# Four-layer graph kernel: the last row block's head sums with the transposed tile as the stationary operand, and a new order of steps

## What was changed

For the last row block of the second graph, each head's transposed tile is the stationary operand and the head's 32 value columns move, so that PSUM receives rows. The copy `pv3` and the transpose `pv3T` of that block are gone. The other seven row blocks keep `sum3`. Both lists of the order are replaced throughout.

```diff
+            if direct(b, c):
+                rows = None
+                for h in range(H3):
+                    rows = add("head3", b, (c, h), four[h], *scores, rows)
+            else:
+                summed = add("sum3", b, c, *four, *scores)
+                rows = add("pv3T", b, c, add("pv3", b, c, summed))
...
+def direct(b, c):
+
+    return b == BATCH - 1 and c == C - 1
...
+            def head3_step(b, part):
+                c, h = part
+                t, name = NUMBER[3, b, h, c], f"head3{c}"
+                if h == 0:
+                    gat_begin(b, name)
+                    for half in range(HALVES):
+                        pe.wait_ge(*gat_taken(b, f"h3{half}"))
+                at = slice(h * DC, (h + 1) * DC)
+                pe.wait_ge(*evacuated(t))
+                for q in range(C):
+                    ins = nc.tensor.matmul(gat_bank(b, name)[:, at], probsT[:, t % TURNED_DEEP, q, :], h3[b][:, q, at],
+                                           start=(q == 0), stop=(q == C - 1))
+                if h == H3 - 1:
+                    ins.then_inc(gat_done, 1)
```

More of the change, by code:

```diff
@@ L59 @@
     "relout": {TENSOR: 0.88}, "y1T": {TENSOR: 0.26}, "targets": {TENSOR: 0.48}, "targets3": {TENSOR: 0.48}, "wh": {TENSOR: 0.52},
-    "sum2": {TENSOR: 1.0}, "y2T": {TENSOR: 0.25}, "h3": {TENSOR: 0.55}, "sum3": {TENSOR: 1.02},
+    "sum2": {TENSOR: 1.0}, "y2T": {TENSOR: 0.25}, "h3": {TENSOR: 0.55}, "sum3": {TENSOR: 1.02}, "head3": {TENSOR: 0.95},
     "pv3T": {TENSOR: 0.12},
@@ L226, in all_needs @@
                 four.append(add("evac", b, tile, add("turn", b, tile, add("exp", b, tile, leaky))))
-            summed = add("sum3", b, c, *four, *scores)
-            rows = add("pv3T", b, c, add("pv3", b, c, summed))
+            if direct(b, c):
[5 more added lines that the diff above has]
+                rows = add("pv3T", b, c, add("pv3", b, c, summed))
             outs.append(add("pv3_out", b, c, rows, outs[-1] if outs else None))
@@ L303, in gat_opens @@
         return f"targets{n}", ("targets_out", n)
+    if stage == "head3":
+        return (f"head3{n[0]}", ("pv3_out", n[0])) if n[1] == 0 else None
     if stage in ("sum2", "sum3", "pv3T"):
@@ L332, in spare, with gat_closes @@
     return f"quad{tile[2] // G0}{tile[3]}"
+def gat_closes(stage, b, n):
+    if stage == "head3":
+        return f"head3{n[0]}" if n[1] == H3 - 1 else None
+    use = gat_opens(stage, b, n)
+    return use and use[0]
 def closes(stage, b, n):
@@ L349, in summed_in @@
         return ("sum", b, b * SUMS0 + SUM_ORDER[b].index((c // BLOCKS, h // G0, c)))
+    if layer == 3 and direct(b, c):
+        return "head3", b, (c, h)
     return ("sum2", b, c) if layer == 2 else ("sum3", b, c)
@@ L382 @@
 STARTS = [
[55 rows of a table removed]
[55 rows of a table added]
 ]
 ENGINES = (
-    "gvvvvtvtststsvtvtvtvstsvstsvstsvststtvstsvstsvstsvstvtstvstsvstsvstvvststtvstsvstsvstvvstststvstsvst"
-    "svstvvstvttvstsvstsvstsvstvtstvstsvstvvstsvststtvstvvstsvstsvstststvtstvvvgvgtstvtsttvvvgvvgvgsvsvtv"
-    "tstvvvgvgtstvtsttvvvgvvgvgsvsvvvvvttttttsttttttsttttttsttttttsttvvgvttvvgvvgtstststvtvsststvvsststvv"
-    "gvvsststvvsststvvgvtstvtstvtstststsvsstvvsstvvsstsvsstststvvsstsvsstvvsstvvsstvtstvvgvvsstsvsstvvsst"
-    "vvsstststvvsstsvsstsvsstvvsstvtstvvgvggvtsvsvtsvsvtvtvststvststvstvtvststtvststvststvststvstststvsts"
-    "tvststvststvststtvststvststvstvtvstststvststvststvstvtvststtvststvststvststvstvtstvstvtvststvststvst"
-    "vttvstvtvststvststvstststvtstvvvgvgtstststtvvvgvvgvgsvsvtvtstvvvgvgtstststtvvvgvvgvgsvsvvvvvttttttvt"
-    "tttttvttttttvttttttvttvvgvttvvgvvtstststvtvsstvtvvsstvtvvgvvsststvvsststvvgvtstvtstvttttsvsstvvsstvv"
-    "sstvvsstvtstvvsstvvsstvvsstvvsstvtstvvgvvsstvvsstvvsstvvsstvtstvvgvvsstvvsstvvsstsvsstststvvgv"
+    "gvvvvtstvtstsvtvtvtvstsvstsvstsvststtvstsvstsvstsvstststvstvvstsvstsvstvttvstsvstsvstsvstvtstvstsvst"
+    "svstsvstvttvstsvstvvstsvstststvstvvstsvstsvstvttvstvvstsvstvvstststvtstvvvgvgtststvttvvvgvvgvgsvsvtv"
+    "tstvvvgvgtstststtvvvgvvgvgsvsvvvvvttttttvttttttvttttttvttttttsttvvgvttvvgvvgtstststvtvsststvvsststvv"
+    "gvvsststvvsststvvgvtstvtstvtstststsvsstvvsstvvsstsvsstststvvsstsvsstvvsstvvsstststvvgvvsstsvsstvvsst"
+    "vvsstststvvsstsvsstvvsstvvsstvtstvvgvggvtsvsvtsvsvtvtvststvststvststvststtvstvtvststvststvstststvsts"
+    "tvststvststvststtvststvstvtvststvstststvststvststvststvststtvststvststvststvstststvststvststvststvst"
+    "vttvststvststvststvstststvtstvvvgvgtstststtvvvgvvgvgsvsvtvtstvvvgvgtstststtvvvgvvgvgsvsvvvvvttttttvt"
+    "tttttvttttttvttttttvttvvgvttvvgvvtstvtstvtvsstvtvvsstvtvvgvvsststvvsststvvgvtstvtstvttttsvsstvvsstvv"
+    "sstvvsstvtstvvsstvvsstvvsstvvsstvtstvvgvvsstvvsstvvsstvvsstvtstvvgvvsstsvsstvvsstsvsststtttvvgv"
 )
@@ L460 @@
 WORK, GAT = USES
+GAT_MADE = [(b, gat_closes(stage, b, n)) for engine, stage, b, n in PLANNED if engine == TENSOR and gat_closes(stage, b, n)]
 MADE = [(b, closes(stage, b, n)) for engine, stage, b, n in PLANNED if engine == TENSOR and closes(stage, b, n)]
@@ L612, in gat_made @@
         def gat_made(b, name):
-            return gat_done, GAT.index((b, name)) + 1
+            return gat_done, GAT_MADE.index((b, name)) + 1
         def gat_bank(b, name):
@@ L1088, in _ @@
                      "wh": wh_step, "sum2": sum2_step, "y2T": y2T_step, "h3": h3_step,
-                     "sum3": sum3_step, "pv3T": pv3T_step}
+                     "sum3": sum3_step, "head3": head3_step, "pv3T": pv3T_step}
             for stage, b, n in steps_of(TENSOR):
@@ L1507, in pv3_out_step @@
                 linked()
-                ps, read = gat_take(b, f"pv3T{c}")
+                rows_in = [f"{'head3' if direct(b, k) else 'pv3T'}{k}" for k in range(C)]
+                ps, read = gat_take(b, rows_in[c])
                 nc.vector.tensor_tensor(t_s[b][:, c].rearrange("p (h d) -> p h d", h=H3),
@@ L1519, in pv3_out_step @@
                 for k in range(C)[rows]:
-                    dve.wait_ge(*gat_taken(b, f"pv3T{k}"))
+                    dve.wait_ge(*gat_taken(b, rows_in[k]))
                 link(nc.vector.tensor_tensor(t_s[b][:, rows], t_s[b][:, rows], y2[b][:, rows], ALU.add))
```

## The computation

```python
h = (node_feats @ W.T + b).reshape(Bb, Nn, Hh, Cc)          # 512 nodes, 4 heads, 32 columns
l_src = jnp.einsum('bihc,hc->bih', h, a_src)
l_dst = jnp.einsum('bjhc,hc->bjh', h, a_dst)
logits = jax.nn.leaky_relu(l_src[:, :, None, :] + l_dst[:, None, :, :], ALPHA)
logits = jnp.where(adj_matrix[..., None] == 1, logits, NEG_INF)
probs = jax.nn.softmax(logits, axis=2)
out = jnp.einsum('bijh,bjhc->bihc', probs, h)
...
x = _layernorm(x + _L3_gnn_ref(x, adj, L3_gnn_W, L3_gnn_b, L3_gnn_a), axis=-1)
```

## Baseline

| what | before |
|---|---|
| time, median of 3 (lowest to highest) | 201.64 us (201.59 to 202.03) |
| the profiled execution: its time / its span | 201.15 us / 199.3 us |
| busy TensorE, VectorE, ScalarE, GpSimd | 89%, 85%, 78%, 24% |
| busy in 180 to 190 us: TensorE, VectorE, ScalarE | 7.52, 9.55, 10.00 us |
| busy in 190 to 199.3 us: TensorE, VectorE, ScalarE | 2.64, 6.20, 1.98 us |
| first norm of layer 3 written (L1424) | starts at 176.6 us |
| first and last store issued (L698) | 177.0 and 197.3 us |

### Its profile

The page is one execution under the profiler, slowest core; times in us unless marked ns, Lnnn a source line. Parts: engine busy times, 40 slices in busy tenths (PEclk is TensorE's granted clock), DMA queues, the critical chain, the costliest instruction groups (busy, mean ns, idle before and its releaser), DMA issues.

```text
span 199.3 us, 5243 instructions; the slowest of 8 cores (198.6 to 199.3 us)
## 1 busy us (share of the span) xinstructions
PE 177.4 (89%) x1787; PEld 130.4 (65%) x1787; DVE 170.0 (85%) x534; ACT 154.6 (78%) x321; POOL 47.2 (24%) x72
## 2 busy tenths in 40 slices
PE   6999999999999999999999998699998979367760
PEld 1546665777778888756697896464976858245530
DVE  0188999999898999995577999999998989999984
ACT  2159899989898988853565984079999999999950
POOL 7910099500201212130040143420020032000031
PEclk9999999999999999999999999999999999999995
DMA  4999812489500000000000000000000000000002
GB/s 115 188 172 177 236 53 89 101 141 213 180 2 3 0 3 0 5 2 3 0 2 3 0 0 5 0 0 3 2 0 5 0 3 0 0 26 7 0 3 79
DMA packets 7002, 9.07 MB, mean 46 GB/s; under 512 B 704, under 2 KB 5952, under 8 KB 6976
## 3 DMA queue, kind: packets, MB, share of 16 engines
q1 hardware_dynamic: 4352, 5.71, 11.7%
q0 software_dynamic: 2336, 2.63, 8.6%
q10 hardware_dynamic: 288, 0.39, 0.6%
HBM read 9.52 MB, written 1.31 MB: 54 GB/s over the span
## 4 chain that ended last, share of the span: by engine, by line
PE 63%; DVE 15%; issue 10%; ACT 8%; DMA 2%; POOL 1%; POOLq 0%; DVEq 0%; ACTq 0%
PE tr_ps L866 17%; PE work_ps L1002 10%; PE acc_ps L879 8%; PE work_ps L982 5%; PE scores_ps L911 4%; DVE masked L1340 4%; PE work_ps L971 3%; PE scores_ps L919 3%; DVE probsT L1346 2%; PE work_ps L834 2%; ACT probs L1140 2%; DMA xT_s<-xT_in 2%; DVE stats L1379 2%; ACT probs L1135 2%; ACT masked L1197 2%
## 5 line engine op out<-in xcount | busy, mean ns | idle before, releaser
L866 PE MATMUL tr_ps<-ident,probs 128*128 128x128 f32 x416 | 61.7, 279 | 8.6 <-ACT probs L1140 6.7
L866 PEld LDWEIGHTS tr_ps<-ident,probs 128*128 128x128 f32 x416 | 46.5, 141 | 27.0 <-ACT probs L1140 12.1
L1135 ACT ACTIVATE probs<-masked,negmax 128x512 f32<-128x512 f32 x64 | 44.0, 723 | 3.3 <-DVE negmax L1340 2.2
L765 POOL TENSOR_TENSOR rstd<-mv,half_neg 128x2 f32<-128x2 f32 x23 | 18.3, 796 | 104.9 <-DVE mv L1382 104.7
L1145 ACT ACTIVATE probsT<-tr_ps 128x512 f32<-128x512 f32 x64 | 36.9, 593 | 6.3 <-PE tr_ps L866 5.6
L1340 DVE CUSTOM_DVE_ANT_0 masked<-scores_ps,bias 128x512 f32<-128x512 f32 x46 | 30.6, 685 | 3.6 <-PE work_ps L911 1.2
L1346 DVE COPY probsT<-tr_ps 128x512 f32<-128x512 f32 x40 | 26.9, 684 | 5.5 <-PE tr_ps L866 5.3
L1140 ACT ACTIVATE probs<-masked 128x512 f32<-128x512 f32 x40 | 28.7, 719 | 0.2
L1002 PE MATMUL work_ps<-wide,y_parts 128*128 128x512 bf16 x96 | 23.3, 379 | 2.0 <-DVE y_parts L1471 1.0
L1197 ACT ACTIVATE masked<-masked,st 128x513 f32<-128x513 f32 x32 | 22.0, 721 | 0.3 <-DVE masked L1340 0.3
L879 PE MATMUL acc_ps<-probsT,V 128*32 128x128 f32 x512 | 16.9, 275 | 0.0
(11 more groups left out here) (223 smaller groups left out, 320.4 us busy)
## 6 DMA issues: line engine op xcount, KB each, us to landing
stack<-parts_d SPq DMA_DIRECT2D x8, 192.0 KB, 7.2
rest_s<-rest_w_in SPq DMA_DIRECT2D x1, 901.0 KB, 9.9
parts_d<-scratch SPq DMA_DIRECT2D x6, 128.0 KB, 1.7
more_s<-more_w_in SPq DMA_DIRECT2D x1, 578.0 KB, 8.3
adj_s<-adj_in POOLq DMA_DIRECT2D x1, 512.0 KB, 9.3
adjT_s<-adjT_in POOLq DMA_DIRECT2D x1, 512.0 KB, 13.9
x_s<-x_in SPq DMA_DIRECT2D x2, 256.0 KB, 9.0
stack<-parts_d SPq DMA_DIRECT2D x4, 128.0 KB, 7.8
```

The lines of the kernel that those rows point to most:

```text
L765: nc.gpsimd.tensor_tensor(rstd[b][:, rows], mv[b][:, rows, 1], half_neg[:, rows], ALU.pow)\
L866: ins = nc.tensor.transpose(tr[t % 2][:, c * P:(c + 1) * P], probs[:, t % DEEP, c * P:(c + 1) * P], ident[:])
L1135: nc.scalar.activation(probs[:, t % DEEP, :], masked[:, t % DEEP, 0:N], ACT.Exp, bias=negmax[:, t:t + 1], scale=-1.0).then_inc(exp_done, 1)
```

## Expected

ScalarE and VectorE were taken to bound the kernel where the change acts. The last store 1.5 us later, less 0.3 us for a lighter VectorE, made 1.2 us more: 202.8 us, 8 times in 10 between 201.5 and 204.0 us.

## Timing with the edit

Change in run time: +0.73%.

| what | before | after |
|---|---|---|
| time, median of 7 | 201.64 us | 203.29 us (202.61 to 204.06) |
| ratio to before, 95% interval | | 1.0073 [1.0055, 1.0091] |
| span of the profiled execution, slowest core | 199.3 us | 201.5 us |
| start of the last norm, mean of the 8 cores | 196.21 us | 195.66 us |
| start of the last store, mean of the 8 cores | 196.90 us | 198.51 us |

By the medians the kernel became 1.65 us slower, although the last norm comes 0.55 us sooner. Between the start of the last norm and the issue of the last store there were 0.69 us before and there are 2.85 us now. The computation ends no later; the output does.

A forecast was written before the change was run, and what follows sets the result against it.

The forecast's parts named there:

- the output queue: SyncE's stores at the end: all eight issued after the delayed norm of the first graph's first half, last one 1.5 us later.
- The last store: Eighth store on SyncE's queue: issued at 198.8 us, against 197.31 us before, 1.5 us later.
- The spacing and the number of stores: SyncE's queue: eight stores from 195.5 us, each 0.47 us after the one before, 7 x 0.47 = 3.3 us.
- the step that missed: Last row block's scaling by VectorE: starts near 193.7 us, 0.85 us sooner than 194.55 us.
- a lighter VectorE: VectorE: may give back time, for which 0.3 us was taken off the 1.5 us.
- the part on the computation: Tail of the last row block: scaling 0.85 us sooner, near 193.7 us.
- The two terms given for it: Last row block: about 1.0 us less without last copy and transpose; 0.65 us more for a third evacuation on ScalarE.
- a third evacuation on ScalarE: Last row block, ahead of the last exponential: the new order adds this evacuation, costing 0.65 us.
- VectorE's occupation: Before the last scaling in the old kernel: VectorE was occupied until the scaling started at 194.55 us.
- A head sum: TensorE after the last evacuation: one head remains, four products of two instructions each, some 0.9 us.
- The case against the forecast: Shuffled order ahead of the tail relieves ScalarE's chain by over 2 us; near 201.0 us; faster by over 0.2%: chance 0.15.

## Looking back

### Why the prediction came out

The main cause of the slowdown is the output queue, as predicted. The change made two things: the last row block's head sums take each head's transposed tile as the stationary operand (the direct sums below), which spares a copy and a transpose, and all steps have a new order. In this order the first graph's first half gets its last norm just ahead of the kernel's last one instead of near 176.6 us; SyncE stores in a fixed order that begins with that half, so all eight stores go out in a row at the end, 0.47 us apart. With only the stores reordered in the changed kernel it took 201.41 us against 201.91 us of the kernel before, ratio 0.9983 [0.9961, 1.0004]; with only the stores held back in the kernel before it took 204.09 us, ratio 1.0100. The changed kernel's ratio is 1.0073, and its median is 1.65 us higher.

The Trainium skill says in "DMA: Bandwidth & Descriptors", section "Issuing engines are not separate DMA queues", that issuing from several engines saves only the sequencer's time to initiate, usually small beside the transfer. Here that time is what costs: each store holds the queue for 0.43 us and lands 1.6 us after its issue, so the transfers overlap and the issues add up, seven steps of some 0.47 us between the first and the last. Whether a second issuing engine would shorten this was not tried.

Point by point:

- The last store was forecast for 198.8 us, 1.5 us later than the 197.31 us of the slowest core before. On the slowest core it was issued at 199.45 us, 2.14 us later; in the mean of the cores at 198.51 us, 1.61 us later. The spacing and the number of stores were right: 3.23 us from the first to the last where 3.3 us were forecast. The 0.65 us that the slowest core is behind the forecast come from the scaling ahead of the stores, the step that missed (below).
- The time was forecast as 202.8 us between 201.5 and 204.0 us, and measured as 203.29 us. The 0.5 us between them are about what two terms promised and didn't give: 0.3 us taken off for a lighter VectorE, which was busy for 170.0 us before and 170.1 us after, and 0.85 us expected of the computation, where the last norm gave 0.55 us. The number came within the range because the burst of stores outweighs both; the part on the computation was wrong in its mechanism.
- The step that missed: the last scaling was put near 193.7 us, 0.85 us sooner than before, since the result would leave TensorE sooner. The two terms given for it, 1.0 us less for the copy and the transpose and 0.65 us more for a third evacuation on ScalarE, come to 0.35 us less and put the result at 193.4 us; the rest of the 0.85 us takes VectorE as free soon after that. On the slowest core the scaling started at 194.52 us against 194.55 us before, and over the cores the last norm came 0.55 us sooner. The result is indeed ready sooner after the last evacuation, 1.16 us (192.76 to 193.92 us) in place of 1.94 us (191.81 to 193.75 us), but VectorE works through its own queue without a gap and reads it 0.6 us after it is there. The profile of before showed it: the transpose was done at 193.75 us and the scaling began at 194.55 us, and on each of the eight cores the result lay ready for 0.79 to 1.32 us. The prediction named VectorE's occupation and then moved the scaling as if TensorE had set it. With the direct sums alone in the old order the kernel took 201.92 us against 201.91 us. There the head sums held up the last transposes, so that the result came later than before (194.18 us in the mean of the cores against 193.16 us), and even that cost nothing: the copy and the transpose were not on the path that ended last.
- In the new order this is different. With the stores reordered, the old sum, copy and transpose put back and two idle-filling groups of matmuls left out, VectorE waited for the transpose on all eight cores, 0.45 us on the one core whose clock stayed at full speed and up to 1.70 us on the others. So the direct sums do earn something once VectorE comes to the scaling sooner.
- The Trainium skill states in "TensorE: Matmul & The Clock Gate", table at the top, that VectorE's queue is strictly first in, first out. The trace agrees, with the result ready at 193.92 us and read at 194.52 us: the scaling, with its input ready, starts behind the norms that were put ahead of it in the order.
- A head sum was put at some 0.9 us by the pace of the weight loads; eight instructions took 0.98 us. Four of them cost TensorE 3.9 us in place of 1.08 us for the sum and 0.33 us for the transpose, but most of that is done before the last evacuation ends: on the slowest core head 3's sum starts within 0.2 us of it.
- The third evacuation on ScalarE did delay the last one: 192.76 us on the slowest core against 191.81 us. In the mean of the eight cores it ends at 191.74 us against 191.22 us, 0.52 us later, so the sign and about the size of the expected 0.65 us were right.
- The case against the forecast, that the new order relieves ScalarE's chain by over 2 us and the kernel ends near 201.0 us, didn't come: the last evacuation comes later, and ScalarE is busy for 154.6 us in both kernels.
- How the 0.55 us of the computation are shared between the order and the direct sums is not settled. Old-order kernels had the last norm at 196.21, 196.68 and 196.69 us in the mean of the cores, the two with the new order and direct sums at 195.66 and 195.76 us. With the new order and the old sum it was 197.01 us, but there on seven of the eight cores TensorE ran at half its clock for all or part of the sum. In time the changed kernel with its stores reordered is not clear of the kernel before.

### What to carry to other kernels

When an order of steps is replaced, follow also what isn't in its lists: a queue that stores results in a fixed sequence turns one early item moved late into a burst of all of them at the end, and from its first store to its last the burst takes the spacing of the issues for each store but one, here 7 x 0.47 us. A shorter chain behind the last evacuation is worth nothing while the engine that reads it is still busy with its own queue; compare the time at which the input is ready with the time at which the reader starts, and do it again after the order has changed, as the same two steps were off the path in one order and on it in the other. To tell such causes apart, reorder or hold back the stores alone, which leaves every compute engine's work as it is.

### What the runs showed of the hardware

TensorE's granted clock fell in a tail in which it had little to do. With the old sum in the new order and the idle-filling matmuls left out, TensorE was busy on the slowest core for 0.66 and 0.65 us of the stretches from 190.0 to 191.5 us and from 191.5 to 193.0 us; the granted clock was 1.00 (2.4 GHz), then 0.84, and 0.50 (1.2 GHz) from 193.0 us on, and the 32 instructions of the sum took 1.93 us instead of 1.08 us. The clock fell on seven of the eight cores. On core 3, busy for 0.63 and 0.61 us of the same stretches, it stayed at 1.00, so the busy time of these stretches alone doesn't decide it. With the direct head sums in the same order TensorE was busy for 1.25 and 1.50 us of them on the slowest core, and the clock was 1.00 in both on all eight. The direct sums, 2.8 times the busy time of the sum and transpose, ran at full speed for the step that matters; whether the idle-filling matmuls would have kept the old sum at speed too is open.

A stationary operand of 128 x 128 took 186 to 192 ns to load in the head sums, one of 128 x 32 in the old sum 106 to 110 ns: the load grows with the columns, but much less than fourfold. The loads of 128 x 128 in the transposes took 140 ns, so the shape alone doesn't fix the time. Loads overlap, so these times don't add up: eight wide ones in a row took 0.97 us and 32 narrow ones 0.81 us.
